# Choice of the routed tokens: 16 steps of four thresholds each, where there were 32 steps of one threshold

**Trace summary.** One profiled execution on the slowest core, in us unless ns is written; L12 is line 12 of the kernel. 1 busy time (PEld: TensorE's weight loads), 2 busy tenths in 40 slices (PEclk: granted clock), 3 DMA queues, 4 the chain that ended last, 5 costly groups with the idle time before them and its releaser, 6 DMA issues. The chain is left out here.

```text
span 12747.2 us, 141965 instructions
## 1 busy us (share of the span) xinstructions
PE 10305.9 (81%) x38876; PEld 4240.4 (33%) x38876; DVE 9214.0 (72%) x12854; ACT 7488.6 (59%) x13124; POOL 7244.4 (57%) x6458
## 2 busy tenths in 40 slices
PE   2635888888888888888888888882888877888888
PEld 1312333333333333333333344441344542222222
DVE  7977999999999999999999544446134434444444
ACT  1366666676666666666676444441555555555555
POOL 2305888888888888888888422220222223444445
PEclk9868999999999999999999999996998888999999
DMA  3345555555555455454554111110721114544554
GB/s 140 126 172 173 177 173 174 169 170 174 172 170 173 167 177 170 168 172 172 173 176 168 70 60 46 46 46 22 251 104 51 41 51 96 126 116 115 124 118 115
DMA packets 259274, 1691.75 MB, mean 133 GB/s; under 512 B 38129, under 2 KB 59774, under 8 KB 203134
## 3 DMA queue, kind: packets, MB, share of 16 engines
q1 hardware_dynamic: 254132, 1681.85, 41.1%
q10 hardware_dynamic: 4394, 1.13, 0.0%
HBM read 1440.40 MB, written 216.76 MB: 130 GB/s over the span
## 5 line engine op out<-in xcount | busy, mean ns | idle before, releaser
L1446 POOL TENSOR_TENSOR mb_hC<-mb_state,mb_C 128x448 f32<-128x448 f32 x3584 | 4024.0, 1136 | 813.1 <-DVE mb_state L1267 789.1
L1374 PE MATMUL mb_pY<-mb_hC,ident 128*128 128x448 f32 x7168 | 3266.7, 542 | 0.8 <-POOL mb_hC L1446 0.8
L1267 DVE TENSOR_TENSOR_SCAN mb_state<-mb_dA,mb_state,mb_pB 128x448 f32<-128x448 f32 x2688 | 3037.9, 1135 | 1.0
L1150 ACT ACTIVATE mb_dA<-mb_delta,Aneg 128x448 f32<-128x448 f32 x3136 | 1970.6, 657 | 464.3 <-DVE mb_delta L1242 409.6
L1251 DVE TENSOR_TENSOR mb_pB<-mb_pB,mb_du 128x448 f32<-128x448 f32 x3136 | 1914.3, 610 | 8.7 <-PE mb_pB L1365 7.5
L2521 POOL TENSOR_TENSOR me_t<-me_t,me_y 128x448 f32<-128x448 f32 x896 | 1050.0, 1172 | 1218.3 <-DVE me_y L2510 1218.3
L1365 PE MATMUL mb_pB<-mb_bc,sel_bc 96*128 96x448 bf16 x3136 | 1113.2, 355 | 630.4 <-DVE mb_state L1267 626.4
L2411 ACT ACTIVATE me_hid<-me_pH,moe_b 128x448 f32<-128x448 f32 x1792 | 1034.1, 631 | 912.4 <-PE me_pH L2357 912.0
L1374 PEld LDWEIGHTS mb_pY<-mb_hC,ident 128*128 128x128 f32 x7168 | 1371.0, 191 | 382.1 <-issue 264.2
L2510 DVE SCALAR_TENSOR_TENSOR me_y<-me_pY,moe_b,me_cwide 128x448 f32<-128x448 f32 x896 | 611.6, 683 | 1134.1 <-PE me_pY L2366 1117.6
L2366 PE MATMUL me_pY<-me_hid,moe_w 128*64 128x448 f32 x3584 | 892.2, 576 | 212.3 <-ACT me_hid L2411 149.1
(11 more groups left out here) (473 smaller groups left out, 17043.0 us busy)
## 6 DMA issues: line engine op xcount, KB each, us to landing
mb_C<-mamba_c SPq DMA_DIRECT2D x896, 896.0 KB, 4.5
me_cwide<-expert_weights SPq DMA_DIRECT2D x224, 896.0 KB, 10.3
mb_B<-mamba_c SPq DMA_DIRECT2D x224, 448.0 KB, 3.7
xe_x<-in_x_dram SPq DMA_DIRECT2D x16, 1568.0 KB, 6.5
dw_x<-in_x_dram SPq DMA_DIRECT2D x16, 1568.0 KB, 9.1
h_conv<-dw_h SPq DMA_DIRECT2D x16, 1568.0 KB, 6.1
hs_h<-h_conv SPq DMA_DIRECT2D x16, 1568.0 KB, 8.1
h_pointwise<-pw_h SPq DMA_DIRECT2D x16, 1568.0 KB, 5.1
```

The source lines that it names most:

```text
L1150: a.activation(dA[:, k % NDA, :], delta[:, g % 2, :], ACT.Exp, scale=S.Aneg[:, n:n + 1]).then_inc(exp_r, 1)
L1267: v.tensor_tensor_scan(h[:, n, :], *terms, h[:, n, CH - 1:CH] if g % NCH > 0 else 0.0, ALU.mult, ALU.add)\
L1374: pe.matmul(pY[:, 0:CH], S.ident[:, :], prod[:, J % NPR, :], start=False, stop=(n == N_ST - 1)).then_inc(y_r, 1)
L1446: g_eng.tensor_tensor(prod[:, J % NPR, :], h[:, n, :], cs[:, n, :], ALU.mult).then_inc(prod_r, 1)
```

**Timings so far.**

| | before |
|---|---|
| time, median of 3 runs | 12747.61 us |
| profiled execution, its time | 12749.1 us |
| profiled execution, its span | 12747.2 us |
| mean granted TensorE clock | 0.937 |
| TensorE matmul busy | 10305.9 us (81%) |
| VectorE busy | 9214.0 us (72%) |
| ScalarE busy | 7488.6 us (59%) |
| GpSimd busy | 7244.4 us (57%) |
| `route_tokens`, issue of its load to issue of its store | 8723.26 to 8922.82 us |

**Reference program.**

```python
def _L2_ffn_ref(x, attention_mask, wr, br, w1, b1, w2, b2):
    b, s, d = x.shape
    weights = (jnp.einsum('bsd,do->bso', x, wr) + br)[..., 0]
    k = max(1, int(CAPACITY * s))
    kk = k - 1 if k > 1 else 1
    _, idx = jax.lax.top_k(weights, k)
    sel_idx = idx[:, :kk]
    sel = jnp.take_along_axis(x, sel_idx[:, :, None], axis=1)
    h = jax.nn.gelu(jnp.einsum('bkd,dh->bkh', sel, w1) + b1)
    y = jnp.einsum('bkh,hd->bkd', h, w2) + b2
    w_sel = jnp.take_along_axis(weights, sel_idx, axis=1)
    y = y * w_sel[..., None]
    batch_idx = jnp.arange(b)[:, None]
    processed = jnp.zeros_like(x).at[batch_idx, sel_idx].set(y)
    return processed + x
```

**Modification.** The weights are loaded four times, onto partitions 0 to 31, 32 to 63, 64 to 95 and 96 to 127. The code is on all 128 partitions. In a step the four groups of 32 partitions try four values of the next two bits (group 0 tries 3, and groups 1 to 3 their own number), each group counts with the same pass, and a flag says whether its count reaches 1567. A matrix product with a 128 x 128 matrix of ones and zeros sums the flags of groups 1 to 3 of the same image onto each of its partitions; the rows of group 0 are zero in it. The sum, 0 to 3, is copied out of PSUM as an integer, shifted, and ORed into the code. There are 16 such steps, written out one behind another, where a loop ran 32. The matrix and the shifted values are made ahead of the steps, from two patterns of GpSimd.

```diff
-    BITS, STEPS = 32, 7
+    WAYS = 4
+    SHIFTS = list(range(30, -1, -2))
...
+        w, junk = sb("w", [P, HW]), sb("junk", [P, HW])
...
-                sp.dma_start(w[:, :], w_all).then_inc(loaded, 16)
+            for j in range(WAYS):
+                sp.dma_start(w[B * j:B * j + B, :], w_all).then_inc(loaded, 16)
...
+        @block.gpsimd
+        def _(g):
+            g.iota(way[:, :], [[0, 1]], base=0, channel_multiplier=1).then_inc(pat, 1)
+            g.iota(diff[:, :], [[-1, P]], base=P, channel_multiplier=1).then_inc(pat, 1)
+
+        @block.tensor
+        def _(pe):
+            for i in range(len(SHIFTS)):
+                pe.wait_ge(st, flagged(i))
+                pe.matmul(ps[:, 0:1], same[:, :], flag[:, :], start=True, stop=True).then_inc(sum_ps, 1)
...
+            v.wait_ge(pat, 2)
+            s.on(v.tensor_scalar(way[:, :], way[:, :], B.bit_length() - 1, None, ALU.logical_shift_right))
+            s.on(v.tensor_scalar(diff[:, :], diff[:, :], B - 1, None, ALU.bitwise_and))
+            s.done(v)
+            s.on(v.memset(way[0:B, :], WAYS - 1))
+            s.on(v.tensor_scalar(same[:, :], diff[:, :], 0.0, None, ALU.is_equal))
+            s.done(v)
+            for i, shift in enumerate(SHIFTS):
+                s.on(v.tensor_scalar(ways[:, i:i + 1], way[:, :], shift, None, ALU.logical_shift_left))
+            s.done(v)
+            s.on(v.memset(same[0:B, :], 0.0))
...
-                with v.Fori(0, BITS) as i:
-                    n = STEPS * i + 4
-                    v.tensor_tensor(trial[:, :], code[:, :], bit[:, :], ALU.bitwise_or).then_inc(st, 1)
...
-                    v.tensor_scalar(eq[:, :], w[:, :], fbits[:, :].bitcast(F32), 0.0, ALU.is_ge, ALU.add,
-                                    accum_out=cnt[:, 0:1])
...
-                    v.tensor_scalar(flag[:, :], cnt[:, 0:1], float(keep), -1.0, ALU.is_ge, ALU.mult).then_inc(st, 1)
-                    v.wait_ge(st, n + 6)
-                    v.tensor_tensor(flag[:, :], flag[:, :], bit[:, :], ALU.bitwise_and)
-                    v.tensor_scalar(bit[:, :], bit[:, :], 1, None, ALU.logical_shift_right)
-                    v.drain()
-                    v.tensor_tensor(code[:, :], code[:, :], flag[:, :], ALU.bitwise_or).then_inc(st, 1)
...
+            for i, shift in enumerate(SHIFTS):
+                s.on(v.tensor_tensor(trial[:, :], code[:, :], ways[:, i:i + 1], ALU.bitwise_or))
+                s.done(v)
+                threshold()
+                v.tensor_scalar(junk[:, :], w[:, :], low, 0.0, ALU.is_ge, ALU.add, accum_out=cnt[:, 0:1])
+                s.on(v.drain())
+                s.done(v)
+                s.on(v.tensor_scalar(flag[:, :], cnt[:, 0:1], float(keep), None, ALU.is_ge))
+                assert s.n == flagged(i)
+                v.wait_ge(sum_ps, i + 1)
+                s.on(v.tensor_copy(step[:, :], ps[:, 0:1]))
+                s.done(v)
+                s.on(v.tensor_scalar(step[:, :], step[:, :], shift, None, ALU.logical_shift_left))
+                s.done(v)
+                s.on(v.tensor_tensor(code[:, :], code[:, :], step[:, :], ALU.bitwise_or))
+                s.done(v)
```

More of the change, by code:

```diff
@@ L1804, in route_tokens, with flagged @@
     keep = keep - 1 if keep > 1 else 1
-    BITS, STEPS = 32, 7
-    st, loaded, stored = S.sem("rt_step"), S.sem("rt_loaded"), S.sem("rt_stored")
+    WAYS = 4
+    SHIFTS = list(range(30, -1, -2))
+    st, loaded, stored, sum_ps, pat = (S.sem(f"rt_{x}") for x in ("step", "loaded", "stored", "passed_sum", "pattern"))
     B = S.B
+    assert WAYS * B == P
+    BEFORE, EACH = 7 + len(SHIFTS), 9
+    def flagged(i):
+        return BEFORE + EACH * i + 6
     with ExitStack() as ctx:
@@ new lines, in route_tokens @@
+        eq, cum, ones, m = (sb(n, [B, HW]) for n in ("eq", "cum", "ones", "m"))
+        code, trial, fbits, way, step = (sb(n, [P, 1], I32) for n in ("code", "trial", "fbits", "way", "way_step"))
+        ways = sb("ways", [P, len(SHIFTS)], I32)
+        diff, same = sb("diff", [P, P], I32), sb("same_image", [P, P])
+        cnt, need, flag = sb("count", [P, 2]), sb("need", [B, 1]), sb("flag", [P, 1])
+        ps = ctx.enter_context(nc.psum_tensor("rt_ps", [P, 512], F32))
+        block = ctx.enter_context(nc.Block())
@@ new lines, in _ @@
+        @block.sync
+        def _(sp):
+            for j in range(WAYS):
+                sp.dma_start(w[B * j:B * j + B, :], w_all).then_inc(loaded, 16)
+            sp.wait_ge(stored, 1)
+            sp.dma_start(m_all, m[:, :]).then_inc(stored, 16)
+            sp.wait_ge(stored, 17)
+        @block.gpsimd
+        def _(g):
+            g.iota(way[:, :], [[0, 1]], base=0, channel_multiplier=1).then_inc(pat, 1)
+            g.iota(diff[:, :], [[-1, P]], base=P, channel_multiplier=1).then_inc(pat, 1)
@@ new lines, in _, with threshold @@
+        @block.tensor
[3 more added lines that the diff above has]
+                pe.matmul(ps[:, 0:1], same[:, :], flag[:, :], start=True, stop=True).then_inc(sum_ps, 1)
+        @block.vector
+        def _(v):
+            s = Step(st)
+            s.on(v.memset(code[:, :], 0))
+            s.on(v.memset(ones[:, :], 1.0))
+            v.wait_ge(pat, 2)
[10 more added lines that the diff above has]
+            s.done(v)
+            def threshold():
+                s.on(v.tensor_scalar(fbits[:, :], trial[:, :], 31, -1, ALU.arith_shift_right, ALU.bitwise_xor))
@@ L1830, in _ @@
                 s.done(v)
-                s.on(v.tensor_scalar(bit[:, :], bit[:, :], BITS - 1, None, ALU.logical_shift_left))
+                s.on(v.tensor_scalar(fbits[:, :], fbits[:, :], -2 ** 31, None, ALU.bitwise_or))
                 s.done(v)
[L1834 to L1841, removed]
@@ L1843, in _ @@
-                v.wait_ge(loaded, 16)
-                with v.Fori(0, BITS) as i:
-                    n = STEPS * i + 4
-                    v.tensor_tensor(trial[:, :], code[:, :], bit[:, :], ALU.bitwise_or).then_inc(st, 1)
-                    v.wait_ge(st, n + 1)
-                    threshold(n + 1)
-                    v.tensor_scalar(eq[:, :], w[:, :], fbits[:, :].bitcast(F32), 0.0, ALU.is_ge, ALU.add,
-                                    accum_out=cnt[:, 0:1])
-                    v.drain().then_inc(st, 1)
-                    v.wait_ge(st, n + 5)
-                    v.tensor_scalar(flag[:, :], cnt[:, 0:1], float(keep), -1.0, ALU.is_ge, ALU.mult).then_inc(st, 1)
-                    v.wait_ge(st, n + 6)
-                    v.tensor_tensor(flag[:, :], flag[:, :], bit[:, :], ALU.bitwise_and)
-                    v.tensor_scalar(bit[:, :], bit[:, :], 1, None, ALU.logical_shift_right)
-                    v.drain()
-                    v.tensor_tensor(code[:, :], code[:, :], flag[:, :], ALU.bitwise_or).then_inc(st, 1)
-                    v.wait_ge(st, n + 7)
@@ L1862, in _ @@
[L1862 to L1878, removed]
@@ L1879, in _ @@
-                v.wait_ge(st, n + 10)
+                s.on(v.tensor_tensor(fbits[:, :], fbits[:, :], trial[:, :], ALU.bitwise_xor))
+                s.done(v)
+            low = fbits[:, :].bitcast(F32)
+            v.wait_ge(loaded, 16 * WAYS)
+            for i, shift in enumerate(SHIFTS):
[11 more added lines that the diff above has]
+                s.on(v.tensor_scalar(step[:, :], step[:, :], shift, None, ALU.logical_shift_left))
+                s.done(v)
+                s.on(v.tensor_tensor(code[:, :], code[:, :], step[:, :], ALU.bitwise_or))
+                s.done(v)
@@ new lines, in _ @@
+            s.on(v.tensor_copy(trial[:, :], code[:, :]))
+            s.done(v)
+            threshold()
+            v.tensor_scalar(m[:, :], w[0:B, :], low[0:B, :], 0.0, ALU.is_gt, ALU.add, accum_out=cnt[0:B, 1:2])
+            v.tensor_scalar(eq[:, :], w[0:B, :], low[0:B, :], None, ALU.is_equal)
+            s.on(v.drain())
+            s.done(v)
+            s.on(v.tensor_tensor_scan(cum[:, :], ones[:, :], eq[:, :], 0.0, ALU.mult, ALU.add))
+            s.on(v.tensor_scalar(need[:, :], cnt[0:B, 1:2], -1.0, float(keep), ALU.mult, ALU.add))
@@ L1882, in routed_ffn @@
+            s.done(v)
+            s.on(v.scalar_tensor_tensor(eq[:, :], cum[:, :], need[:, 0:1], eq[:, :], ALU.is_le, ALU.mult))
+            s.done(v)
+            s.on(v.tensor_tensor(m[:, :], m[:, :], eq[:, :], ALU.add))
+            s.done(v)
+            v.tensor_tensor(m[:, :], m[:, :], w[0:B, :], ALU.mult).then_inc(stored, 1)
 def routed_ffn(nc, S, xb_pairs, s_pairs, m_rows, t2_pairs):
```

**Effect.** Change in run time: -0.50%.

The changed kernel takes 12693.10 us (median of 5 runs, 12671.20 to 12699.48), the kernel before beside it 12747.61 us (5 runs, 12717.43 to 12783.89). The ratio is 0.9950, with an interval from 0.9928 to 0.9972: 36 to 92 us less. The kernel is faster, by 0.5%.

A forecast was written before the change was run, and what follows sets the result against it. VectorE alone was taken to bound the search stretch: 76 us saved by 16 steps of 6.0 us, less 9 us for start and fetching, gives 67 us less. Forecast 12680 us, range 12662 to 12708 us.

The forecast's parts named there:

- VectorE works alone there: Search, 8728 to 8900 us: matmuls, ScalarE and GpSimd 0.00 us busy, so its 172.4 us go straight to the kernel's end.
- A pass over four times the partitions: Each search step: the pass over 128 partitions for 32, same 3136 elements in each, stays at 3.47 us.
- The new step: Search: 0.72 to the pass, 3.67 pass to flag, 0.7 short operations, 0.9 TensorE; 6.0 us a step.
- the way to TensorE and back: Each new search step: the product's wait, 0.9 us, from a similar product's 0.7 us, clock 0.50 and a 128x128 matrix.
- the flag and three short operations: Behind each pass: flag, then dependent copy, shift and OR at about 0.18 us each, 0.7 us together.
- a forecast of 76: Whole search: 16 steps of 6.0 us, 96 us, for 172.4 us in 32 steps; 76 us less.
- The start: From the load's issue to the first trial, 3.9 us before: four loads and a longer setup cost 5 us more.
- The 4 us for fetching the written-out code: Search block: sixteen written-out steps, and TensorE and GpSimd taking part, may cost 4 us more in fetching.
- 67 us were forecast: Net gain: 76 us from the search less 9 us for start and fetching, 67 us less.
- The way to a slower kernel: Later work, 3780 us, loses 2% through granted clock after the shorter rest: 76 us added, 12756 us; slower 0.02.

**Why the prediction was right, and where its terms were off.**

**The gain is the 16 steps that are gone; this was forecast and is shown.** The prediction said that VectorE works alone there, so that each step of the search goes straight to the end. The search took 172.42 us in 32 steps and takes 92.45 us in 16, 80.0 us less, and the stretch from the issue of the weights' load to the issue of the mask's store is 74.3 us shorter. With the new form kept and only the 32 steps put back, the stretch was 217.9 us and the kernel 21 us slower than before (ratio 1.0017, interval 1.0008 to 1.0027). With the loop of the kernel before cut to 16 steps and nothing else changed, the stretch was 86.3 us shorter and the kernel 97 us faster.

**A pass over four times the partitions was said to cost the same; it does.** It took 3467 ns over 32 partitions and 3479 ns over 128. The Trainium skill, page "VectorE: DVE Perf Modes", section "Why `tensor_reduce` can't reduce along partition axis", says that each of the 128 partition lanes is an independent pipeline with no path across. The trace agrees with the first half: 96 more partitions add 12 ns. The second half was not tested; this kernel brings the four groups together through TensorE.

**The new step was forecast at 6.0 us and measured 5.78.** The mis-sized term is the way to TensorE and back. The prediction took the 0.7 us wait of a similar product, made it 0.9 us for the lower clock and the larger matrix, and counted the flag and three short operations beside it at 0.7 us. VectorE in fact waits 0.68 us, and from flag to the end of the OR it is 1.37 us. The trace of the kernel before had rows that would have given this: a product from the same line as the similar one, and one with a 128 x 128 operand. The first two lines are VectorE's waits for them, the last two the windows around them, where the granted clock (third number from the end) is 0.50.

```profile
614.46 0.16 DVE L479 COPY h_lim<-h_lim_ps 128x2 f32<-128x2 f32 x1 [0.67 <-PE h_lim_ps L467]
...
719.77 0.28 DVE L517 TENSOR_REDUCE n_rows<-n_bn_ps 32x64 f32<-32x128 f32 x1 [0.71 <-PE n_bn_ps L561]
...
613.00:615.00 2.00, 0.58 (x2) 0.49 (x2) 1.17 (x6) 0.00 (x0) 0.00 (x0) 0.50 0.00 0
...
718.00:721.00 3.00, 1.13 (x5) 1.03 (x5) 1.55 (x10) 0.00 (x0) 0.00 (x0) 0.50 0.00 0
```

VectorE waited 0.67 and 0.71 us for them, so neither the lower clock nor the larger matrix called for 0.9 us. Without the product the step was 5.13 us, so the product's whole price is 0.64 us a step, since without it a short gap between two dependent operations is left. The search came out 80 us shorter for a forecast of 76.

**The start was forecast 5 us longer and is 5.65 us longer.** The four loads make it so. The written-out shifts and the matrix were ready 4.39 us before the last load had landed, so none of the longer setup is on the path.

**The 4 us for fetching the written-out code did not appear.** The gaps between dependent short operations are 0.03 to 0.04 us in the last step as in the first, and from the store of the router weights to the first load it is 8.4 us before and after. What the new form did bring is a saving that the prediction did not name: at each turn of the old loop VectorE stood still for 0.39 us. That is more than the rest of the new step adds: an old step took 5.39 us, and a new one without its product 5.13. In all, the search is 80.0 us shorter and the start 5.65 us longer, so the stretch is 74.3 us shorter where 67 us were forecast. The measured 12693.10 us is above the forecast of 12680 us all the same; the stretch itself was shorter than forecast, so this distance lies outside it, in code that both kernels share, where single executions scatter by more than that.

**The way to a slower kernel was a later loss of granted clock through the shorter rest; it was not taken.** The danger named was that TensorE, after a shorter pause, would be granted less clock in all later stages and lose the gain again. The first pair of profiles seemed to speak for it: identical code behind the store took 3849 us for 3824 at a mean clock of 0.92 for 0.93, and the medians were only 54.5 us apart. With 12 of the 16 steps left out, the stretch was 143.5 us shorter than before and the time 151 us lower. With 81 passes added ahead of the search, the stretch was 363.5 us longer than in that run and the time 357 us longer. A loss of a third, as the first pair suggested, would have made this 242 us. Run again, the changed kernel was 75 us faster than before, where its stretch is 74.3 us shorter. So 54.5 and 75.2 us are two samples of one difference, and the time goes with the stretch one for one, as far as runs that scatter by tens of microseconds can tell.

**What stays open.** In the profiled executions the part behind the store took between 3824 and 3856 us, and the part ahead of the load between 8696 and 8723 us, with the same code. The three longest are the two of the changed kernel and the one without its product. A fixed cost of the new form of 25 us behind the store, as in the first pair, is excluded: with 12 of the 16 steps left out the gain would have been some 118 us, and its interval is 133 to 175 us; with 81 passes added the loss would have been 245 us, and its interval is 190 to 231 us. A cost of up to some 10 us is not excluded. The scatter shows in the granted clock too: of the 24 runs of the kernel before that stood beside the experiments, the shortest (12738.33 us) has a mean of 0.938 and the longest (12780.52 us) 0.935, with the same code. A good part of it lies far from the search: the last stage, the experts, takes 2178 to 2206 us in the eight profiled executions (from the first matmul of its second product to the last), and it begins some 1.6 ms behind the store. What sets off a longer or a shorter execution was not tried.

**The clock in the search itself.** The granted clock was 0.50, its level of 1.2 GHz, over the whole search, before and after, with a product of 0.58 us in each step of 5.78 us. The Trainium skill, page "TensorE: Matmul & The Clock Gate", section "What's actually happening", says that the throttled state is the default and that activity releases it. The trace agrees: with TensorE busy for 9.38 of 117 us the clock stayed at 0.50, and in a window of 280 us in the feed-forward stage behind it, of which TensorE is busy for 264, it is 1.00. What the lower clock costs in the search can at most be part of the 0.64 us a step.

**What to carry to other kernels.**

When a serial search has idle partitions, more candidates can be tested in one pass at the price of one, and the price of doing so is bringing the verdicts together: here 0.64 us against a step of 5.39 us. Count the fixed part of a step as well as its pass, since it is the fixed part that the halving removes too; and check whether the copies of the data on the other partitions land in time, since here they were the largest loss beside the product. Before a difference in code that nobody touched is given a cause, vary the suspected quantity far beyond the change (here the rest from 88 to 452 us) and see whether the difference follows.

**What the runs showed of the hardware.**

Four loads of the same 401 KB, issued within 1.7 us, landed 4.1 to 8.2 us behind their issues and put the first use 9.57 us behind the first issue. One such load landed after 3.7 us, with the first use at 3.92 us. The three more loads thus cost 5.65 us.

A loop on VectorE, with semaphore counts worked out from its counter, cost 0.39 us of idle time a turn, some ten times the gap of 0.03 to 0.04 us between two dependent short operations.

VectorE waited 0.67 to 0.71 us for a small product of TensorE at a granted clock of 0.50, with 32 x 128 and with 128 x 128 operands alike.

Rests of TensorE between 88 and 452 us left no effect on the 3.8 ms behind them that stands out from the scatter, and identical work there took 3824 to 3856 us from one execution to another.
